# A Mamba-2 layer with a gating feed-forward: the convolution's sum ends in the projection's PSUM bank, with another order on all engines

### What does this kernel compute?

```python
xn = _layernorm(x)                                   # x: (2, 4096, 512), float32
zxbcdt = xn @ W_in
z, xBC = zxbcdt[..., :1024], zxbcdt[..., 1024:2304]  # x 1024, B 128, C 128 channels
dt = softplus(zxbcdt[..., -16:] + dt_bias)
xBC = silu(causal_depthwise_conv(xBC, conv_w, 4 taps) + conv_b)
A = -exp(A_log)
y = ssd(x * dt, A * dt, B, C, CHUNK) + x * D         # 16 heads of 64; state 128
# ssd: Y_diag = C B^T masked by exp(segsum(A)) times x; Y_off = C state exp(cumsum(A));
#      a state is carried from chunk to chunk
y = y * silu(z)
s = (y * rsqrt(mean(y * y) + EPS) * norm_w) @ W_out
g = silu(sigmoid(xr @ W_r) * (square(relu(xk @ W_k)) @ W_v))
out = x + s * g
```

### Which lines change?

The taps are taken in the other order: ScalarE starts with the oldest, and VectorE adds the three newer ones, the last of which writes its sum into the projection's PSUM bank, over the values that it reads, instead of the SBUF buffer. Tanh and the closing product read that bank. A bank is now released by the closing product (`conv_done`) instead of by the last tap (`tap_done`); the SBUF buffer is released by the last tap instead of the closing product. The lists of all five engines have another order; `new_state` of the fourth unit moves into the next tile. In the lists of ScalarE and VectorE the middle part is left out here.

```diff
@@ -1041,20 +1041,20 @@
 
     def body(n, first_tile, last_tile):
         if not last_tile:
+            load_columns(n + 1)
             load_x(n + 1)
-            load_columns(n + 1)
             load_cum(n + 1, 0)
+        load_grow(n, 2)
         load_grow(n, 3)
-        load_grow(n, 2)
         if not last_tile:
             load_cum(n + 1, 1)
-        if not first_tile:
-            store_out(n - 1)
-        if not last_tile:
             load_grow(n + 1, 1)
             load_cum(n + 1, 3)
             load_cum(n + 1, 2)
             load_grow(n + 1, 0)
+        if not first_tile:
+            store_out(n - 1)
+        if not last_tile:
             load_dec(n + 1)
         load_rest(n, first_tile)
 
@@ -1087,6 +1087,8 @@
             if not first_tile:
                 pool.wait_ge(S["off_done"], 8 * n)
                 pool.wait_ge(S["state_set"], 4 * n)
+            else:
+                pool.wait_ge(S["w_lo_set"], KD)
         elif i == 2:
             pool.wait_ge(S["off_done"], 8 * n + 4)
             pool.wait_ge(S["decayed"], 4 * n + 2)
@@ -1132,30 +1134,28 @@
 
     def body(n, first_tile, last_tile):
         if not first_tile:
-            gate_y(n - 1, 2)
             sum_half(n - 1, 0)
-        grow_ct(n, 0)
-        if not first_tile:
             gate_y(n - 1, 3)
             sum_half(n - 1, 1)
             sum_all(n - 1)
+            rms_factor(n - 1)
+        decay_state(n, 0, first_tile)
+        grow_ct(n, 0)
+        if not first_tile:
+            add_residual(n - 1, 0)
         grow_ct(n, 1)
-        if not first_tile:
-            rms_factor(n - 1)
-            add_residual(n - 1, 0)
-        decay_state(n, 0, first_tile)
         if not first_tile:
             add_residual(n - 1, 1)
         decay_state(n, 1, first_tile)
-        gate_y(n, 0)
         decay_state(n, 2, first_tile)
         grow_ct(n, 2)
         grow_ct(n, 3)
+        gate_y(n, 0)
+        gate_y(n, 1)
         decay_state(n, 3, first_tile)
-        gate_y(n, 1)
+        gate_y(n, 2)
 
     steps(pool, body)
-    gate_y(N - 1, 2)
     sum_half(N - 1, 0)
     gate_y(N - 1, 3)
     sum_half(N - 1, 1)
@@ -1181,10 +1181,10 @@
     def conv_in(n, q, first_tile):
         j = ORDER[q]
         act.wait_ge(S["proj_done"], n * NT + q + 1)
-        if q >= 2 or not first_tile:
-            act.wait_ge(S["conv_done"], n * NT + max(q - 1, 0))
-        nc.scalar.activation(acc[:, q % 2, :], proj_ps[q % 2][:, HALO:W], ACT.Identity,
-                             bias=tap_bias[:, j:j + 1], scale=taps[:, j, N_TAP - 1:N_TAP])\
+        if q >= 2:
+            act.wait_ge(S["tap_done"], (n * NT + q - 1) * 3)
+        nc.scalar.activation(acc[:, q % 2, :], proj_ps[q % 2][:, 1:1 + T], ACT.Identity,
+                             bias=tap_bias[:, j:j + 1], scale=taps[:, j, 0:1])\
             .then_inc(S["acc_done"], 1)
 
     def conv_tanh(n, q, first_tile):
@@ -1195,7 +1195,8 @@
             act.wait_ge(S["wo_lo_set"], XT)
         elif q % 2 == 0 and not first_tile:
             act.wait_ge(S["y_done"], 4 * n - 3 + max(q - 2, 0) // 2)
-        nc.scalar.activation(xs[:, max(q - 2, q % 2), :], acc[:, q % 2, :], ACT.Tanh).then_inc(S["tanh_done"], 1)
+        nc.scalar.activation(xs[:, max(q - 2, q % 2), :], proj_ps[q % 2][:, HALO:W], ACT.Tanh)\
+            .then_inc(S["tanh_done"], 1)
 
     def decay(n, u):
 
@@ -1250,43 +1251,43 @@
     def body(n, first_tile, last_tile):
         conv_in(n, 0, first_tile)
         conv_in(n, 1, first_tile)
+        decay(n, 4)
+        if not first_tile:
+            y_high(n - 1, 2)
         conv_tanh(n, 0, first_tile)
         if not first_tile:
-            y_high(n - 1, 2)
             squares(n - 1, 0)
         conv_tanh(n, 1, first_tile)
+        z_tanh(n, 0, first_tile)
+        conv_in(n, 2, first_tile)
...
         z_tanh(n, 2, first_tile)
         if not last_tile:
             decay(n + 1, 2)
-        y_high(n, 0, first_tile)
+        z_tanh(n, 3, first_tile)
         if not last_tile:
             round_x(n + 1)
-        z_tanh(n, 3, first_tile)
+        y_high(n, 0, first_tile)
         if not last_tile:
             decay(n + 1, 3)
         y_high(n, 1, first_tile)
@@ -1334,13 +1335,14 @@
 
     def conv_tap(n, q, i):
 
-        t = 2 - i
+        t = i + 1
         j = ORDER[q]
+        to = proj_ps[q % 2][:, HALO:W] if i == 2 else acc[:, q % 2, :]
         if i:
             dve.wait_ge(S["tap_done"], (n * NT + q) * 3 + i)
         else:
             dve.wait_ge(S["acc_done"], n * NT + q + 1)
-        nc.vector.scalar_tensor_tensor(acc[:, q % 2, :], proj_ps[q % 2][:, t + 1:t + 1 + T], taps[:, j, t:t + 1],
+        nc.vector.scalar_tensor_tensor(to, proj_ps[q % 2][:, t + 1:t + 1 + T], taps[:, j, t:t + 1],
                                        acc[:, q % 2, :], ALU.mult, ALU.add).then_inc(S["tap_done"], 1)
 
     def conv_out(n, q, first_tile):
@@ -1351,7 +1353,7 @@
             dve.wait_ge(S["ct_done"], 4 * n)
             dve.wait_ge(S["g_done"], n)
         out = (bt, ct)[q][:, :] if q < 2 else x
-        nc.vector.scalar_tensor_tensor(out, x, 1.0, acc[:, q % 2, :], ALU.add, ALU.mult)\
+        nc.vector.scalar_tensor_tensor(out, x, 1.0, proj_ps[q % 2][:, HALO:W], ALU.add, ALU.mult)\
             .then_inc(S["conv_done"], 1)
 
     def by_head(n, m, first_tile):
@@ -1431,84 +1433,83 @@
 
     def body(n, first_tile, last_tile):
         if not first_tile:
-            add_y(n - 1, 4)
             add_state(n - 1, 3)
-            y_low(n - 1, 0)
-            add_y(n - 1, 5)
+            add_y(n - 1, 6)
         conv_tap(n, 0, 0)
+        if not first_tile:
+            y_low(n - 1, 1)
         conv_tap(n, 0, 1)
         conv_tap(n, 0, 2)
         conv_tap(n, 1, 0)
         conv_tap(n, 1, 1)
+        conv_out(n, 0, first_tile)
         conv_tap(n, 1, 2)
         if not first_tile:
-            add_y(n - 1, 6)
-        conv_out(n, 0, first_tile)
+            add_y(n - 1, 7)
         conv_out(n, 1, first_tile)
         conv_tap(n, 2, 0)
         conv_tap(n, 2, 1)
         conv_tap(n, 2, 2)
-        if not first_tile:
-            y_low(n - 1, 1)
         conv_tap(n, 3, 0)
+        conv_tap(n, 3, 1)
         conv_out(n, 2, first_tile)
-        conv_tap(n, 3, 1)
-        if not first_tile:
-            add_y(n - 1, 7)
         conv_tap(n, 3, 2)
+        if not first_tile:
+            y_low(n - 1, 2)
+        conv_out(n, 3, first_tile)
+        mask_g(n, first_tile)
...
         conv_tap(n, 9, 2)
         mask(n, 2)
+        conv_out(n, 9, first_tile)
+        add_state(n, 1)
+        mask(n, 3)
         add_y(n, 0)
-        conv_out(n, 8, first_tile)
-        add_y(n, 1)
-        conv_out(n, 9, first_tile)
         by_head(n, 2, first_tile)
         by_head(n, 3, first_tile)
-        add_state(n, 1)
-        mask(n, 3)
+        add_y(n, 1)
+        z_gate(n, 1)
+        add_y(n, 2)
+        z_gate(n, 2)
+        add_y(n, 3)
         add_state(n, 2)
-        add_y(n, 2)
-        add_y(n, 3)
-        z_gate(n, 1)
-        z_gate(n, 2)
         z_gate(n, 3)
+        add_y(n, 4)
+        add_y(n, 5)
+        y_low(n, 0)
 
     dve.wait_ge(ahead.params_loaded, 16 * ahead.N_SMALL)
     nc.vector.tensor_scalar(taps[:, :, :], taps[:, :, :], 0.5, None, ALU.mult).then_inc(S["taps_halved"], 1)
@@ -1520,10 +1521,7 @@
     for j in range(XT):
         split_low(j)
     steps(dve, body)
-    add_y(N - 1, 4)
     add_state(N - 1, 3)
-    y_low(N - 1, 0)
-    add_y(N - 1, 5)
     add_y(N - 1, 6)
     y_low(N - 1, 1)
     add_y(N - 1, 7)
@@ -1547,7 +1545,7 @@
         if q == 0:
             pe.wait_ge(S["x_set"], 4 * (n + 1))
         if q >= 2:
-            pe.wait_ge(S["tap_done"], (n * NT + q - 1) * 3)
+            pe.wait_ge(S["conv_done"], n * NT + q - 1)
         elif not first_tile:
             pe.wait_ge(S["gz_done"], 4 * n - 1 + q)
         lo = W_X + ORDER[q] * P
@@ -1561,7 +1559,7 @@
         elif u == 1:
             pe.wait_ge(S["gm_done"], n + 1)
         elif u >= 2:
-            pe.wait_ge(S["tap_done"], (n * NT + NT - 3 + u) * 3)
+            pe.wait_ge(S["conv_done"], n * NT + NT - 3 + u)
         v = slice(HALO, W)
         for b in range(2):
             cols = slice((2 * u + b) * P, (2 * u + b + 1) * P)
@@ -1666,46 +1664,48 @@
             last.then_inc(S["part_done"], 1)
 
     def body(n, first_tile, last_tile):
+        if not first_tile:
+            new_state(n - 1, 3)
         project(n, 0, first_tile)
         project(n, 1, first_tile)
         if not first_tile:
             output(n - 1, 0)
+        z_part(n, 0, first_tile)
         project(n, 2, first_tile)
         project(n, 3, first_tile)
-        z_part(n, 0, first_tile)
-        project(n, 4, first_tile)
-        if not first_tile:
-            output(n - 1, 1)
         b_pair(n, first_tile)
         chunk_products(n)
+        if not first_tile:
+            output(n - 1, 1)
+        project(n, 4, first_tile)
         project(n, 5, first_tile)
+        if not first_tile:
+            output(n - 1, 2)
```

(117 more changed lines are left out.)

### What did one profiled run look like?

How to read it: one execution, slowest core, us unless ns; L and a number is a source line. 1 busy time by engine, 2 the same in 40 slices (tenths; PEclk the granted TensorE clock), 3 DMA queues, 4 the chain that set the end, 5 groups by cost and what they waited for, 6 DMA issues and landing times.

```text
span 2452.8 us, 51160 instructions
## 1 busy us (share of the span) xinstructions
PE 2344.2 (96%) x16720; PEld 1984.1 (81%) x16720; DVE 1935.9 (79%) x3357; ACT 1432.5 (58%) x3243; POOL 1154.2 (47%) x932
## 2 busy tenths in 40 slices
PE   4999999999959999999999999999999999999998
PEld 3777777777748888888888888888888888888886
DVE  4787878787857888788888878888878888887876
ACT  3556565656556656566656566665656666665663
POOL 2333333333304555555545555555555555555555
PEclk8999999999979999999999999999999999999999
DMA  6233332232243334445333434433343533344341
GB/s 188 102 108 106 108 106 108 106 109 106 104 147 105 113 113 133 135 134 160 113 113 121 139 121 155 139 113 113 125 143 124 160 123 113 116 130 135 139 138 53
DMA packets 158588, 301.48 MB, mean 123 GB/s; under 512 B 26464, under 2 KB 65376, under 8 KB 158048
## 3 DMA queue, kind: packets, MB, share of 16 engines
q1 hardware_dynamic: 158560, 301.13, 37.6%
HBM read 230.80 MB, written 70.29 MB: 123 GB/s over the span
## 4 chain that ended last, share of the span: by engine, by line
PE 53%; issue 10%; POOL 6%; DVE 1%; ACT 1%; DMA 1%; POOLq 0%; SPq 0%; ACTq 0%; DVEq 0%
PE s_proj L1542 19%; PE s_out L1542 14%; PE s_state_ps L1542 4%; PE s_g_ps L1542 4%; PE s_state_ps L1610 3%; POOL s_ct_grown L1080 3%; PE s_pair L1640 3%; PE s_out L1640 1%; PE s_out L1625 1%; POOL ahead_w_in_raw L1096 1%; POOL s_state L1096 1%; PE s_pair L1598 1%; PE s_pair L1625 1%; PE s_g_ps L1584 1%; DMA ahead_w_in_raw<-cum_rows 1%
## 5 line engine op out<-in xcount | busy, mean ns | idle before, releaser
L1542 PE MATMUL s_proj<-s_x_hi,s_w_hi 128*128 128x260 f32 (+1 forms) x1792 | 532.5, 297 | 32.2 <-DVE s_w_lo L1379 20.6
L1542 PE MATMUL s_proj<-s_x_lo,s_w_hi 128*128 128x260 f32 (+1 forms) x1792 | 507.2, 283 | 0.0
L1542 PE MATMUL s_proj<-s_x_hi,s_w_lo 128*128 128x260 f32 (+1 forms) x1792 | 504.8, 282 | 0.0
L1343 DVE SCALAR_TENSOR_TENSOR ahead_w_in_raw<-s_proj,ahead_taps,ahead_w_in_raw 128x256 f32<-128x256 f32 x960 | 452.2, 479 | 44.5 <-ACT ahead_w_in_raw L1186 26.5
L1210 ACT ACTIVATE ahead_w_in_raw<-ahead_w_in_raw,s_cum 128x128 f32<-128x128 f32 x1024 | 325.2, 389 | 175.6 <-DMA ahead_w_in_raw<-cum_rows 175.1
L1080 POOL TENSOR_TENSOR s_ct_grown<-s_ct_grown,s_ct 128x1024 f32<-128x1024 f32 x128 | 304.4, 2389 | 170.7 <-DMA s_ct_grown<-grow_rows 142.1
L1542 PEld LDWEIGHTS s_proj<-s_x_hi,s_w_hi 128*128 128x128 f32 x1792 | 339.0, 189 | 54.9 <-DVE s_w_lo L1379 21.1
L1542 PEld LDWEIGHTS s_proj<-s_x_lo,s_w_hi 128*128 128x128 f32 x1792 | 339.5, 189 | 10.4 <-issue 7.7
L1542 PEld LDWEIGHTS s_proj<-s_x_hi,s_w_lo 128*128 128x128 f32 x1792 | 339.6, 190 | 0.0
L1186 ACT ACTIVATE ahead_w_in_raw<-s_proj,ahead_tap_bias,ahead_taps 128x256 f32<-128x256 f32 x320 | 178.8, 559 | 255.9 <-DVE s_xs L1354 134.9
L1104 POOL TENSOR_TENSOR s_gz<-s_xs,s_gz 128x512 f32<-128x512 f32 x128 | 169.2, 1322 | 210.7 <-DVE s_xs L1408 210.7
(11 more groups left out here) (192 smaller groups left out, 5785.2 us busy)
## 6 DMA issues: line engine op xcount, KB each, us to landing
s_ct_grown<-grow_rows SPq DMA_DIRECT2D x128, 512.0 KB, 5.9
ahead_w_in_raw<-cum_rows SPq DMA_DIRECT2D x128, 512.0 KB, 6.3
s_xh<-xh_cols SPq DMA_DIRECT2D x32, 520.0 KB, 8.8
s_xl<-xl_cols SPq DMA_DIRECT2D x32, 520.0 KB, 9.7
f_u<-in_L_attn_u SPq DMA_DIRECT2D x16, 1024.0 KB, 5.3
xh_cols<-f_xs_hi SPq DMA_DIRECT2D x16, 1024.0 KB, 4.6
xl_cols<-f_xs_lo SPq DMA_DIRECT2D x16, 1024.0 KB, 7.1
s_gate<-gate_rows SPq DMA_DIRECT2D x32, 512.0 KB, 7.6
```

The costliest lines, as they stand in the source:

```text
L1343: nc.vector.scalar_tensor_tensor(acc[:, q % 2, :], proj_ps[q % 2][:, t + 1:t + 1 + T], taps[:, j, t:t + 1], acc[:, q % 2, :], ALU.mult, AL ...
L1542: last = nc.tensor.matmul(out, a(k), b(k), start=(k == 0 and j == 0), stop=(k == blocks - 1 and j == 2))
```

### What were the times without the change?

| | |
|---|---|
| time before, median of 3 runs (lowest to highest) | 2454.94 us (2454.0 to 2458.89) |
| time of the profiled execution | 2454.51 us |
| its span | 2452.8 us |
| TensorE matmul busy (PE) | 2344.2 us, 96% |
| VectorE busy (DVE) | 1935.9 us, 79% |
| ScalarE busy (ACT) | 1432.5 us, 58% |
| GpSimd busy (POOL) | 1154.2 us, 47% |
| mean granted clock of TensorE | 0.989 of full speed |

### What did the forecast say?

The prediction took TensorE, busy 96% of the second phase, as the bound. Removing most of the 31.1 us wait for the grown C, about -31 us, with the bank's longer hold covered, gave 2424 us, range 2406 to 2456.

### What happened to the run time?

New time over old: 1.0063, so slower.

The changed kernel took 2472.63 us (median of 5 runs, 2469.61 to 2478.01) against 2458.21 us for the kernel before, measured beside it; the ratio is 1.0063, with a 95% interval of 1.0044 to 1.0081. It is slower.

The account below looks back on a forecast made before the run.

Parts of the forecast that it names:

- The gain that was forecast: TensorE's second-phase wait of `off` for the grown C on GpSimd, 31.1 us in 30 waits: most goes, about -31 us.
- little more than that wait: Second phase: matmul work is unchanged, so the time can fall by little more than the 31.1 us wait.
- The step that failed: Projection bank held through tanh and closing product: release work of 3.1 us fits in 4.3 us, 1.2 us to spare.
- where it is tightest: Between two uses of a projection bank on TensorE: a projection (1.43 us) and an output part (2.88 us), 4.3 us.
- off the path: ScalarE's extra reads of PSUM were held not to lie on the path; no size given.
- The rival: VectorE puts one more 1.4 us operation before each tile's closing product: 45 us against 31 gained, about 2469 us; slower: 0.20.

### Why was the prediction wrong?

**The main cause.** The changed kernel took 2472.6 us where 2424 were forecast, because TensorE waited for a PSUM bank in every tile. The new order of ScalarE's list puts decays of the third unit ahead of the tanh of the first projection, and the load that they need is issued only after the tile before has ended its last `off`. Tanh waits for that load, the closing product for tanh, and the third projection for the bank that the product releases: 52.6 us of TensorE's waits, 1.31 us in the tile looked at. Moving one load ahead in the loads' list took the changed kernel from 2472.6 to 2413.05 us, and moving the decays behind the tanh instead took it to 2416.6 us; the wait fell to 7.7 and 7.0 us, which lie in the first tile. Of the 59.6 us that the moved load gave, 44.9 are this listed wait, and about 8 are what 31 waits cost beyond their listed length, an estimate; the rest was not tracked down.

**The gain that was forecast came.** The prediction counted on 31 us from TensorE's wait for C grown by the decays, which `off` needs. That wait fell from 31.1 to 1.5 us. The new order gave more than that: with that load issued early it is 1.8% faster than the kernel before (2456.1 to 2413.05 us, 43 us). The prediction held that the time can fall by "little more than that wait"; this left out that TensorE's own work gets shorter when its narrow matmuls stand together (5.59 to 4.94 us for the same two `diag`, two `off`, one `new_state` and one transposition).

**The step that failed.** The prediction added up what stands between the end of a projection and the release of its bank (0.56 + 3 x 0.48 + 0.41 + 0.69 = 3.1 us for first tap, three taps, tanh and closing product), set it against 4.3 us of other work on TensorE "where it is tightest", and concluded that 1.2 us were to spare. This adds durations as if ScalarE and VectorE were free when the work arrives. The tightest place by TensorE's own work was not the one that stalled. Between the first and third projections stand about 7.2 us (a projection of 1.43, an output part of 2.88, and a z part of 24 matmuls, twice a projection's 12). The release there took 8.3 us instead of 3.1 in the tile looked at, because of what stands ahead of tanh in ScalarE's list: 2.92 us of idle time for a load, 1.9 us of decays, then a rounding. Each engine's list had to be read from the stretch's start, with the arrival of what each entry waits for.

**ScalarE taken as off the path.** The prediction said that its extra reads of PSUM are off the path. The reads cost nothing that shows (tanh even fell from 413 to 379 ns), but the engine is not off the path: it was busy 57% of the span and still held up TensorE, by the order of its list.

**The rival had the time and not the cause.** The prediction's way of ending slower gave 2469 us, by one more operation of 1.4 us on VectorE ahead of a product in each tile. What stood ahead was on ScalarE and in the loads. That 2472.6 us came near it is chance: it is the net of 36.1 us more of listed waits (the one for the grown C gone, the one for the bank come) and of shorter work on TensorE.

**Is the held bank to blame?** Not in the changed order with the load early: with the sum in SBUF that order took 2415.6 us, with the sum in the bank 2413.05. With the load late it adds: 2452.2 us with the sum in SBUF, 2472.6 in the bank. In the old order it is ruinous, 2614.1 us. So the sum in the bank needs the new order, but the new order does not need the sum in the bank: the order did the gaining, and the place of one load in it, together with the bank held until the product, did the losing.

**Left open.** The wait for the rounded x (17.3 us) is there in the changed kernel and stays, at 16 us, with the load moved and with the decays moved; with the new order and the sum in SBUF it is 3.6 us, where TensorE waits 18.8 us in all for a product of VectorE ahead of `new_state` instead. No run tried its cause, but the trace of the changed kernel points to the same pattern: ScalarE stood 5.51 us for another load of decay rows, until 1470.45, and then worked without a pause on three halves of decays and two tanhs of z ahead of that rounding, which ended at 1479.13; TensorE waited 0.55 us for it.

### What carries over to other kernels?

When a buffer's release moves to a later operation, follow that operation's whole engine list back to the last thing in it that can wait, loads included; adding up the durations of the release chain prices it as if each engine stood idle for it. An entry that nobody needs yet, placed ahead of one that releases a buffer, was harmless here only where its own input arrived early: one load moved up two places was worth 59.6 us. A large fall in the busy time of an engine that doesn't set the end can be worth nothing: with that load early, VectorE was busy for 1910.4 us with the sum in SBUF and 1795.5 us with the sum in the bank, and the times were 2415.62 and 2413.05 us.

### What did the runs show of the hardware that was not expected?

The mean of 690 ns for the closing product was not its usual time. Its line in the kernel before, and then in the changed kernel (count: least/median/most ns):

```profile
L1354 DVE SCALAR_TENSOR_TENSOR s_xs<-s_xs,ahead_w_in_raw x256: 406/415/1583, 742.5 to 2417.7; 128x256 f32<-128x256 f32 x128
```

```profile
L1356 DVE SCALAR_TENSOR_TENSOR s_xs<-s_xs,s_proj x256: 406/410/423, 742.2 to 2435.9; 128x256 f32<-128x256 f32 x128
```

With both inputs in SBUF the median was 415 ns and the longest 1583; with one in PSUM none took over 423. The long ones fall on GpSimd's work: counted in the trace of the kernel before, the 65 products of over 490 ns all started during a GpSimd instruction. A VectorE subtraction is hit in the same way: in the kernel before, one with both inputs in SBUF, of 0.68 us elsewhere, started during a GpSimd multiplication and ended 0.55 us behind it:

```profile
1480.40 2.34 DVE L1414 TENSOR_TENSOR s_y_lo<-s_gz,s_y_hi 128x512 fp32r<-128x512 f32 x1
```

```profile
1479.80 2.39 POOL L1080 TENSOR_TENSOR s_ct_grown<-s_ct_grown,s_ct 128x1024 f32<-128x1024 f32 x1
```

The Trainium skill, page "SBUF — State Buffer", section "Who interferes with whom", says that a VectorE instruction with two SBUF inputs contends with a GpSimd instruction that reads SBUF, and one with at most one SBUF input does not (outside VectorE's two-port modes). The traces agree: 1583 ns at most against 423. Order and place both bear on it. The new order with the sum in SBUF took the subtractions off GpSimd's work (178.9 to 93.1 us in all) and put the products on it (174.2 to 214.5 us); the sum in the bank then freed the products (105.5 us). With the sum in the bank in the old order the contention reached the chain that ended last: there such a subtraction took 2.21 us just ahead of the product that released a bank.
